# Scores and thresholds by halves of the columns, transposes between them, and the mask's diagonal on Pool

## The edit

The sixteen units of scores and thresholds are half rows of 512 columns: the left halves of all eight rows first, then the right halves. The transposes of node rows 0 to 3 need the left halves alone and stand behind units 9, 11, 13 and 15 in PE's program. They use PSUM slots 2 and 3; the later ones use slots 1 to 3. DVE makes the masks of rows 0 and 1 behind thresholds 12 and 14, the other six behind the last threshold. Pool sets the diagonal blocks with `affine_select`.

```diff
@@ -199,6 +199,13 @@
         def y_bank(e):
 
             return ps[:, 3 - e]
+
+        UNITS = 2 * S
+        TURN_SLOT = (2, 3, 2, 3, 1, 2, 3, 1)
+
+        def turns_kept(t):
+
+            return max(u for u in range(t) if TURN_SLOT[u] == TURN_SLOT[t]) + 1
 
         def place_of(s):
 
@@ -486,6 +493,11 @@
             pool.wait_ge(noise_ready, 2)
             low_h(2, 0)
             low_h(3, 1)
+            for s in range(S):
+                node = slice(s * P, s * P + P)
+                pool.wait_ge(nmask_offdiag, s + 1)
+                pool.affine_select(out=nmask[:, s, node], in_=nmask[:, s, node], compare_op=ALU.not_equal, fill=1.0, base=0,
+                                   pattern=[[-1, P]], channel_multiplier=1).then_inc(nmask_ready, 1)
 
             with pool.Fori(0, (PAIRS - 2) // 2) as i:
                 for k in range(2):
@@ -602,7 +614,7 @@
             high_fixed(3)
             for s in range(S):
                 act.wait_ge(sym_done, s + 1)
-                act.copy(adj_t[:, s], ps[:, 1 + s % 3]).then_inc(adj_t_ready, 1)
+                act.copy(adj_t[:, s], ps[:, TURN_SLOT[s]]).then_inc(adj_t_ready, 1)
 
             def square_edges(s):
 
@@ -791,17 +803,25 @@
                 dve.tensor_tensor(feats_lo[:, half], ps[:, FEATS, half], feats_hi[:, half].bitcast(F32),
                                   ALU.subtract).then_inc(feats_lo_ready, 1)
 
-            for s in range(S):
+            def threshold(n):
+
+                half, s = n // S, n % S
                 dve.wait_ge(noise_ready, s + 1)
-                dve.wait_ge(sim_done, s + 1)
-                dve.tensor_tensor(adj[:, s], ps[:, s % 4], noise[:, s], ALU.is_gt).then_inc(adj_ready, 1)
-
-            for s in range(S):
-                node = slice(s * P, s * P + P)
+                dve.wait_ge(sim_done, n + 1)
+                dve.tensor_tensor(adj[:, s, HALVES[half]], bank(n % 4), noise[:, s, HALVES[half]],
+                                  ALU.is_gt).then_inc(adj_ready, 1)
+
+            def mask(s):
+
                 dve.wait_ge(adj_t_ready, s + 1)
                 dve.tensor_tensor(nmask[:, s], adj[:, s], adj_t[:, s], ALU.max).then_inc(nmask_offdiag, 1)
-                dve.wait_ge(nmask_offdiag, s + 1)
-                dve.tensor_tensor(nmask[:, s, node], nmask[:, s, node], ident_bf[:], ALU.max).then_inc(nmask_ready, 1)
+
+            for n in range(UNITS):
+                threshold(n)
+                if n in (12, 14):
+                    mask(n // 2 - 6)
+            for s in range(2, S):
+                mask(s)
 
             def weigh(s):
 
@@ -1097,32 +1117,38 @@
                 if s % KS == KS - 1:
                     mm.then_inc(row_done, 1)
 
-            def similar(s, left_, right_, opens=False, closes=False, halves=HALVES):
-                for half in halves:
-                    mm = pe.matmul(ps[:, s % 4, half], left_[:, s * P:s * P + P], right_[:, half],
-                                   start=opens, stop=closes)
-                return mm
-
-            for n, half in enumerate(HALVES):
-                pe.wait_ge(feats_hi_ready, n + 1)
-                for s in range(FEATS):
-                    similar(s, feats_hi, feats_hi, opens=True, halves=(half,))
-            pe.wait_ge(feats_lo_ready, 2)
-            for s in range(S):
-                if s >= FEATS:
-                    if s > FEATS:
-                        pe.wait_ge(adj_ready, s - FEATS)
-                    similar(s, feats_hi, feats_hi, opens=True)
-                similar(s, feats_hi, feats_lo)
-                similar(s, feats_lo, feats_hi, closes=True).then_inc(sim_done, 1)
-
-            def transpose_edges(s):
-                if s >= 3:
-                    pe.wait_ge(adj_t_ready, s - 2)
+            def transpose_edges(t):
+
+                if t < KS:
+                    pe.wait_ge(adj_ready, S)
+                else:
+                    pe.wait_ge(adj_ready, UNITS)
+                if TURN_SLOT[t] in TURN_SLOT[:t]:
+                    pe.wait_ge(adj_t_ready, turns_kept(t))
                 for d in range(S):
-                    mm = pe.matmul(ps[:, 1 + s % 3, d * P:d * P + P], adj[:, d, s * P:s * P + P], ident_bf[:],
+                    mm = pe.matmul(ps[:, TURN_SLOT[t], d * P:d * P + P], adj[:, d, t * P:t * P + P], ident_bf[:],
                                    start=True, stop=True)
                 mm.then_inc(sym_done, 1)
+
+            def similar(n, left_, right_, opens=False, closes=False):
+                half, s = HALVES[n // S], n % S
+                return pe.matmul(bank(n % 4), left_[:, s * P:s * P + P], right_[:, half], start=opens, stop=closes)
+
+            pe.wait_ge(feats_hi_ready, 1)
+            for n in range(4):
+                similar(n, feats_hi, feats_hi, opens=True)
+            pe.wait_ge(feats_lo_ready, 1)
+            for n in range(UNITS):
+                if n == 4:
+                    pe.wait_ge(feats_hi_ready, 2)
+                    pe.wait_ge(feats_lo_ready, 2)
+                if n >= 4:
+                    pe.wait_ge(adj_ready, n - 3)
+                    similar(n, feats_hi, feats_hi, opens=True)
+                similar(n, feats_hi, feats_lo)
+                similar(n, feats_lo, feats_hi, closes=True).then_inc(sim_done, 1)
+                if n >= 9 and n % 2:
+                    transpose_edges(n // 2 - 4)
 
             def common_step(s, c):
                 for half in HALVES:
@@ -1139,13 +1165,11 @@
                                    skip_group_check=True)
                 mm.then_inc(inside_done, 1)
 
-            pe.wait_ge(adj_ready, S)
-            transpose_edges(0)
-            transpose_edges(1)
-            transpose_edges(2)
+            transpose_edges(4)
+            transpose_edges(5)
             for c in range(S):
-                if c + 3 < S:
-                    transpose_edges(c + 3)
+                if c + 6 < S:
+                    transpose_edges(c + 6)
                 pe.wait_ge(nmask_ready, c + 1)
                 common_step(0, c)
```

## The program it belongs to

```python
# x: (64, 128, 1024) f32; weight = adj: (128, 128); bias: (128,); gumbel: (1024*1024, 2)
h = jnp.maximum(_layernorm(x), 0.0)
xp = jnp.transpose(h, (2, 0, 1))                    # n = 1024 nodes
x_avg = xp.mean(axis=1)
x_norm = x_avg / jnp.maximum(jnp.linalg.norm(x_avg, axis=-1, keepdims=True), 1e-12)
sim = (x_norm @ x_norm.T + 1.0) * 0.5
score0 = sim.reshape(-1) + gumbel[:, 0]
score1 = 1.0 - sim.reshape(-1) + gumbel[:, 1]
adj = (score0 > score1).reshape(n, n)               # thresholds
adj_sym = jnp.clip(adj + adj.T, 0.0, 1.0)           # needs the transposes
nmask = jnp.clip(adj_sym + jnp.eye(n), 0.0, 1.0)    # the mask and its diagonal
common = nmask @ nmask.T
valid = adj_sym * (common > 1.0) > 0
W = adj * jnp.where(valid, common / common.max() * common, 0.0)
deg = W.sum(axis=0)
dinv = jnp.where(deg > 0, deg ** (-0.5), 0.0)
xw = jnp.einsum('nbt,to->nbo', xp, weight)
out = jnp.einsum('sd,sbt->dbt', dinv[:, None] * W * dinv[None, :], xw) + bias
return x + jnp.transpose(out, (1, 2, 0))
```

## Where the time went without the edit

| | |
|---|---|
| median of 3 runs | 856.79 us (856.74 to 860.64) |
| the profiled execution | 857.2 us, span 855.4 us |
| busy: PE, DVE, ACT, Pool | 95%, 82%, 52%, 29% of the span |
| graph stage, 125.4 to 136.0 us: PE, DVE, ACT, Pool busy | 9.82, 8.88, 4.59, 4.03 us |
| graph stage, 136.0 to 146.0 us: PE, DVE, ACT, Pool busy | 7.66, 7.64, 7.43, 0.50 us |
| loop over pairs, 198.0 to 855.0 us: PE busy | 651.21 of 657.00 us |

### One profiled run, no edit

The page is one execution under the profiler, slowest core; times in us unless marked ns, Lnnn a source line. Parts: engine busy times, 40 slices in busy tenths (PEclk is TensorE's granted clock), DMA queues, the critical chain, the costliest instruction groups (busy, mean ns, idle before and its releaser), DMA issues.

```text
span 855.4 us, 14006 instructions
## 1 busy us (share of the span) xinstructions
PE 813.1 (95%) x4690; PEld 417.9 (49%) x4694; DVE 698.9 (82%) x1001; ACT 445.1 (52%) x590; POOL 245.4 (29%) x247
## 2 busy tenths in 40 slices
PE   2999978978999999999999999999999999999997
PEld 0433545443555555555555555555555555555553
DVE  4999857998888888888888888888888888888885
ACT  2888826974444444444444444444444444444440
POOL 2776662001222222222222222222222222222220
PEclk7899999999999999999999999999999999999999
DMA  9799790001222233323222222222222222222212
GB/s 354 275 397 363 288 409 28 1 25 49 100 100 99 100 107 112 107 104 109 105 99 101 99 99 99 99 100 100 99 99 100 99 100 100 99 100 99 99 50 98
DMA packets 28936, 110.50 MB, mean 129 GB/s; under 512 B 2888, under 2 KB 3024, under 8 KB 27856
## 3 DMA queue, kind: packets, MB, share of 16 engines
q1 hardware_dynamic: 28880, 109.66, 35.1%
HBM read 76.09 MB, written 33.56 MB: 128 GB/s over the span
## 4 chain that ended last, share of the span: by engine, by line
PE 76%; issue 12%; POOL 6%; DMA 3%; DVE 1%; ACT 1%; POOLq 0%; SPq 0%; DVEq 0%; ACTq 0%
PE ps L1181 65%; PE ps L1161 3%; PE ps L1162 3%; PE ps L1163 3%; POOL share L458 3%; PE ps L1053 2%; DMA x<-in_x_dram 2%; DMA bias_sb<-in_L_gnn_bias_dram 1%; POOL h_lo L484 1%; PE ps L1071 0%; POOL affine L446 0%; POOL affine L448 0%; DVE result L962 0%; POOL newton_c L444 0%; POOL newton_b L442 0%
## 5 line engine op out<-in xcount | busy, mean ns | idle before, releaser
L1181 PE MATMUL ps<-right,left 128*128 128x512 f16 x2688 | 591.5, 379 | 6.2 <-ACT u L590 2.1
L1181 PEld LDWEIGHTS ps<-right,left 128*128 128x128 f16 x2688 | 259.7, 98 | 311.2 <-ACT u L596 2.6
L484 POOL TENSOR_TENSOR h_lo<-h,h_hi 128x1024 f16<-128x1024 f32 x62 | 165.5, 2670 | 531.9 <-ACT h_hi L555 531.9
L578 ACT CAST left<-z 128x512 f16<-128x512 f32 x217 | 125.9, 618 | 191.0 <-DVE z L919 108.7
L937 DVE TENSOR_TENSOR left<-z,left 128x512 f16<-128x512 f32 x217 | 143.6, 686 | 21.7 <-ACT left L578 21.7
L962 DVE SCALAR_TENSOR_TENSOR result<-result,bias_sb,x 128x1024 f32<-128x1024 f32 (+1 forms) x65 | 138.2, 2127 | 0.1
L551 ACT ACTIVATE h<-x,norms 128x1024 f32<-128x1024 f32 x62 | 76.9, 1241 | 97.9 <-POOL h_lo L484 94.2
L1053 PE MATMUL ps<-x,ident 128*128 128x512 f32 x188 | 85.8, 610 | 13.7 <-ACT x L508 13.5
L1161 PE MATMUL ps<-w_hi,h_hi 128*128 128x128 f16 x496 | 87.4, 220 | 3.4 <-issue 3.1
L1163 PE MATMUL ps<-w_hi,h_lo 128*128 128x128 f16 x496 | 87.4, 221 | 0.0
L1162 PE MATMUL ps<-w_lo,h_hi 128*128 128x128 f16 x496 | 87.4, 221 | 0.0
(11 more groups left out here) (142 smaller groups left out, 550.5 us busy)
## 6 DMA issues: line engine op xcount, KB each, us to landing
x<-in_x_dram SPq DMA_DIRECT2D x32, 1024.0 KB, 7.1
x<-in_x_dram SPq DMA_DIRECT2D x64, 512.0 KB, 4.0
out_dram<-result SPq DMA_DIRECT2D x63, 512.0 KB, 2.9
x<-in_L_gnn_gumbel_dram SPq DMA_DIRECT2D x6, 1024.0 KB, 10.2
pairs<-in_L_gnn_gumbel_dram SPq DMA_DIRECT2D x2, 1024.0 KB, 10.8
dinv_row<-dinv_dram SPq DMA_DIRECT2D x1, 512.0 KB, 3.6
out_dram<-result SPq DMA_DIRECT2D x2, 256.0 KB, 2.3
w_in<-in_adj_dram SPq DMA_DIRECT2D x1, 64.0 KB, 6.6
```

Source lines behind the costliest of these rows:

```text
L484: pool.tensor_tensor(h_lo[:, parity], h[:], h_hi[:, parity], ALU.subtract).then_inc(h_lo_ready, 1)
L578: act.copy(left[:, parity, k, 0], z[:, of]).then_inc(left_hi_ready, 1)
L1181: mm = pe.matmul(bank(BANK[k]), left[:, parity, k, left_part, i * P:i * P + P], right[:, right_half, i, RIGHT[k]], start=(k in OPENS and n ...
```

## A guess before measuring

The last mask row was taken to release the tail: last threshold at 138.8 us, then transpose, four copies, last mask and diagonal, ready at 144.25, 1.4 us earlier. That gave 855.4 us, range 853.9 to 857.4.

## Measured

The edit hardly moved the run time (-0.19%).

| | before | after |
|---|---|---|
| median of 20 runs each | 858.56 us (856.52 to 860.64) | 857.16 us (856.14 to 858.32) |
| ratio, 95% interval | | 0.9981 (0.9973 to 0.9989) |
| the profiled execution | 857.2 us, span 855.4 us | 857.41 us, span 855.6 us |
| last threshold ends | 136.55 us | 139.26 us |
| last diagonal ends | 145.67 us | 144.89 us |

What follows compares the result with a forecast made beforehand.

Steps and rivals of the forecast that it cites:

- the sum: From thresholds through copies to the last mask row: ready at 144.25 us, 1.4 us earlier than before.
- A mask that is ready earlier moves the tail by as much: Behind the last mask row, ready at 145.67 us before: the whole tail moves by the same time, nothing more.
- The first threshold comes 1.2 earlier: At the start of the scores: six matmuls instead of ten precede the first threshold, which starts near 125.5 us.
- the forecast's own row: PE's score matmuls at the granted clock of 0.50: the profile row cited had seven in 2.80 us.
- DVE paces the masks and diagonals of the kernel before at 0.92 a row: Behind the last threshold before: DVE sets the pace of eight rows, mask 0.69 and diagonal 0.22 us each.
- Sixteen half thresholds at 0.70 make 11.2: DVE's threshold stage: sixteen half rows at about 0.70 us make 11.2 us instead of 9.84.
- The copies start when ACT is done with the second h_hi: ACT's first copies: transposes ready near 131.6 us, but ACT has the second h_hi until 134.29.
- DVE's first mask waits for the first copy: Between the last thresholds: DVE's first mask and PE's third transposes wait for copy 0, ending near 135.3 us.
- The last threshold at 138.8: End of DVE's thresholds: put at 138.8 us, 2.2 later than before.
- Behind the last threshold 0.55 for a transpose, 3.7 for four copies and 1.2 for the last mask and diagonal: Last threshold to complete mask: 0.55 transpose, 3.7 four copies, 0.1 and 0.7 last mask, 0.4 Pool's diagonal.
- the 0.4 of the forecast: Pool's last diagonal: estimated at 0.4 us, twice the 0.22 that DVE took.
- The last diagonal at 144.25: End of the mask stage: last mask row ready at 144.25 us, 1.4 us earlier than before.

## Looking back

### Why the prediction was right in its size, and which of its steps missed

The main cause of the gain is that half of the transposes need only the left halves of the thresholds. ACT's copies of the eight transposed rows, 7.43 us in a row, used to begin 0.71 behind the last threshold, and everything up to the complete mask hung on them. Now four are done before the last threshold. A kernel whose transposes all stand behind the scores, but still wait for the left halves alone, had a ratio to before of 0.9983 (0.9973 to 0.9993); with that one wait changed to all thresholds it was 1.0000 (0.9989 to 1.0011), the medians went from 857.30 to 858.51, and the way from the last threshold to the last diagonal grew from 8.40 to 9.43 us. The whole change had 0.9981 (0.9973 to 0.9989). In the trace of the first of these two the mask is complete 1.07 earlier than before, counted from the norms (24.55 against 25.62): 0.72 of it comes behind the last threshold, 0.35 ahead of it.

The forecast was 1.4 us less than before, at 855.4 with a range of 853.9 to 857.4. The medians of 20 runs differ by 1.4 and the ratio gives 1.6. The base had moved up with more runs, from 856.79 to 858.56, so the time of 857.16 came to lie only 0.24 below the range's upper end. That the 1.4 of the forecast meets a measured 1.4 to 1.6 is in part luck, since the two traces show 0.78 at the last diagonal where the sum has 1.4. Step by step:

- A mask that is ready earlier moves the tail by as much. In the trace the last diagonal is 0.78 earlier and DVE's second instruction on the edges 0.64 earlier (149.19 against 149.83). The 0.14 is lost because Pool's last diagonal but one took 0.80 in place of 0.29 beside DVE's last mask, so that PE could start the products of the last two rows only at 144.67, one after the other. The end of this one execution was not earlier. PE ran at a granted clock of 0.50 from 178 to 184 us and in part around 200, and from the last diagonal to `live_max`, which DVE reads from PE near 181.7, it took 36.84 against 35.97 before. The changed kernel with Pool's second h_lo moved, whose clock was 1.00 there, took 36.09. So 0.75 of it goes with the clock. The forecast did not have this term; it is as large as the gain.
- The first threshold comes 1.2 earlier because four matmuls fewer stand before it. From the end of the norms it was 1.0 (5.65 against 6.66). The 1.2 does not follow from the forecast's own row: seven matmuls in 2.80 make 1.6 for four.
- DVE paces the masks and diagonals of the kernel before at 0.92 a row. This was misread. ACT's copies come every 0.92 too, and with the diagonals taken off DVE it waited for the copies and nothing came earlier. The sum was not hurt, as it counts copies.
- Sixteen half thresholds at 0.70 make 11.2. They took 10.50 where nothing stood between them, 0.66 each.
- The copies start when ACT is done with the second h_hi (the high part of the split h), at 134.3. They started at 134.00, right behind it.
- DVE's first mask waits for the first copy. This step missed. The mask was issued at 135.28 and then took 1.58 us in place of 0.68, until Pool's subtraction for h_lo (the low part of the split h) ended at 136.32 and 0.54 more. The first copy had ended at 135.01, and PE's third transposes, which were to wait for it too, came at 135.15 without a gap behind the scores. With that subtraction moved behind the diagonals the mask took 0.68, and the kernel had a ratio to before of 0.9975 (0.9965 to 0.9986), which overlaps that of the whole change. So it was Pool and not the copy that held it. The Trainium skill ("SBUF — State Buffer", who interferes with whom) says that a VectorE instruction with two SBUF inputs contends with a GpSimd instruction that reads SBUF, and that the one which comes second is blocked for the whole of the first. The trace agrees: mask and subtraction each have two SBUF inputs, while the threshold at 134.67, with one input in PSUM, took its usual 0.69 beside the same subtraction. Only the end is not quite by that rule: the mask ended 0.54 behind the subtraction and not its full 0.68.
- The last threshold at 138.8: it was 139.26, 0.46 later. The first threshold was already 0.31 later than the 125.5 of the forecast. From there the forecast had 13.3 and the trace 13.45, but of other parts: the held mask is 0.9 longer, and DVE waits 0.52 and 0.53 for PE, which makes transposes between the scores (the forecast left 0.7 for waits), while the sixteen thresholds take about 0.9 less.
- Behind the last threshold 0.55 for a transpose, 3.7 for four copies and 1.2 for the last mask and diagonal, 5.45 in all: it was 5.63. The copies began 0.71 behind the last threshold and took 3.76, the rest 1.16. Pool's last diagonal took 0.29 and started 0.14 behind the mask, near the 0.4 of the forecast.
- The last diagonal at 144.25: it was 144.89, from 0.46 at the last threshold and 0.18 behind it. By the trace of before the mask's gain is thus 0.8 and not 1.4.

That the measured 1.4 to 1.6 still fits may have a reason outside the sum. When the granted clock stays at 0.50 until 128 us, the kernel before reaches its last diagonal 1.3 later (26.94 against 25.62 from the norms). The changed kernel with the diagonals on DVE took 25.44 under the same low clock, so against 26.94 it gains 1.5, while in the traces whose clock was back by 126 us the change gained 0.9 (24.73 against 25.62). The halves put fewer matmuls ahead of the first threshold, so a low clock should cost them less. This is argued from single traces and not shown. It agrees with the narrower spread of the times (856.1 to 858.3 after, 856.5 to 860.6 before). Against it stands the kernel whose transposes wait for all thresholds: it has the halves too, took 26.50 under a low clock, and its runs were no faster than before. Where the rest of the 1.6 comes from stays open. The interval of the ratio, 0.9 to 2.3 us, reaches down to the 0.9 that the traces at the higher clock show.

Two other parts of the change brought nothing of their own. The diagonals on Pool, put alone into the kernel before, gave 1.0007 (0.9992 to 1.0023) and 0.6 us more behind the last threshold; with the diagonals given back to DVE the changed kernel stayed at 0.9982. The place of the transposes between the scores, and of two masks between the thresholds, starts ACT 1.9 us sooner and loses 2.1 in waits: against the kernel that has both behind the scores and thresholds, PE's last score ends 1.8 later (137.20 against 135.41) and DVE's last threshold 3.0 later (139.26 against 136.21).

### What to carry to other kernels

Where a serial chain on one engine (here eight copies) starts behind an all-to-all dependence, look first for an order of the work ahead of it that completes part of its inputs early; where the consumers stand in the program matters less. Before an instruction is moved to spare an engine, look at what that engine waits for next: DVE was paced by copies every 0.92 us, and its freed 0.22 turned into idle time plus a handover. A gain of a microsecond is read from marks inside the stage, from several traces with the granted clock beside them, and not from the spans of two executions.

### What the runs showed of the hardware that was not expected

- The granted clock changes between executions of one program. The kernel before ran its scores from 126 to 128 us at 1.00 in one trace and 0.50 in the other, behind the same 16 small matmuls, which began 0.06 and 0.05 us after the end of the row norms, and the same gap of PE (2.62 us) before them. The Trainium skill ("TensorE: Matmul & The Clock Gate", Part 1) says that the gate's window runs free of the kernel and that the number of slow matmuls varies from run to run. The traces agree: six matmuls in 126 to 128 us against ten.
- DVE and Pool hold each other up in both directions, and the profile counts the wait as busy time of the instruction that is held. A mask on DVE took 1.58 us beside Pool's subtraction in place of 0.68. The longest of Pool's eight 128x128 `affine_select` took 0.80 us in place of 0.29 while DVE's last mask ran (143.77 to 144.46):

```profile
143.77 0.69 DVE L817 TENSOR_TENSOR nmask<-adj,adj_t 128x1024 bf16<-128x1024 bf16 x1
```
```profile
143.81 0.80 POOL L499 TENSOR_SCALAR_AFFINE_SELECT nmask<-nmask 128x128 bf16<-128x128 bf16 x1 [0.69 <-DVE nmask L817]
```
